# A fused attention and feed-forward block: groups 1 to 3 walk their matrix jobs in another order

### What does this kernel compute?

```
xn = layernorm(x)                              # x: (8, 2048, 512), no weights
# linear attention, 16 heads of 32
q, k, v = split(xn @ Wqkv.T + bqkv)
q = elu(q * scale) + 1;  k = elu(k * scale) + 1
kcs = cumsum(k, time);   kvcs = cumsum(k * v, time)
y = q * kvcs / clip(sum_over_head(q * kcs), 1e-3)
attn = y @ Wproj.T + bproj
# feed-forward with token shift
xr = mu_r * xn + (1 - mu_r) * xn_prev          # xn_prev: the row one step earlier
xk = mu_k * xn + (1 - mu_k) * xn_prev
ffn = sigmoid(xr @ W_r) * (relu(xk @ W_k) ** 2 @ W_v)
out = x + attn + ffn
```

### What does the change do?

The lists of ScalarE, VectorE and GpSimd for these groups are rearranged to match, and the helpers that find a job's bank and `ex` slot look it up by group. No operation is added or removed. The core of the diff:

```diff
@@ -33,10 +33,26 @@
         ("p", 0), ("p", 1), ("p", 2), ("p", 3)]
 NJ = len(JOBS)
 POS = {job: n for n, job in enumerate(JOBS)}
+
+
+LATER_JOBS = [("k", 0), ("v", 0), ("q", 0), ("f", 0), ("k", 1), ("v", 1), ("q", 1), ("f", 1), ("f", 2), ("f", 3),
+              ("k", 2), ("v", 2), ("q", 2), ("r", 0), ("w", 0), ("r", 1), ("k", 3), ("v", 3), ("q", 3),
+              ("w", 1), ("r", 2), ("w", 2), ("r", 3), ("w", 3),
+              ("p", 0), ("p", 1), ("p", 2), ("p", 3)]
+assert sorted(LATER_JOBS) == sorted(JOBS) and LATER_JOBS[-1] == JOBS[-1]
+
+
+def jobs_of(g):
+    return JOBS if g == 0 else LATER_JOBS
 FIRST = 4
 
 EX = 4
-EX_JOBS = [job for job in JOBS if job[0] in "kqfr"]
+EX_KINDS = "kqfr"
+EX_COUNT = CB * len(EX_KINDS)
+
+
+def ex_jobs_of(g):
+    return [job for job in jobs_of(g) if job[0] in EX_KINDS]
...
-        def ex_of(m, e):
-            return ex[:, EX_JOBS.index((m, e)) % EX]
+        def ex_number(g, m, e):
+            return EX_COUNT * g + ex_jobs_of(g).index((m, e))
+
+        def ex_of(g, m, e):
+            return ex[:, ex_number(g, m, e) % EX]
 
         def ex_free(eng, g, m, e):
 
-            before = len(EX_JOBS) * g + EX_JOBS.index((m, e)) - EX
+            before = ex_number(g, m, e) - EX
             if before >= 0:
-                m0, e0 = EX_JOBS[before % len(EX_JOBS)]
-                eng.wait_ge(ex_read[m0], CB * (before // len(EX_JOBS)) + e0 + 1)
+                g0, n0 = divmod(before, EX_COUNT)
+                m0, e0 = ex_jobs_of(g0)[n0]
+                eng.wait_ge(ex_read[m0], CB * g0 + e0 + 1)
 
         def bank(g, m, e):
-            return psum[:, (NJ * g + POS[m, e]) % RING]
+            return psum[:, (NJ * g + jobs_of(g).index((m, e))) % RING]
 
...
@@ -394,38 +414,36 @@
 
             for g in range(1, GROUPS):
                 times_q(g, 0)
-                times_q(g, 1)
-                if g < LAST:
-                    row_rstd(g + 1)
                 ka_low(g, 0)
                 y_low(g, 0)
+                times_q(g, 1)
+                if g < LAST:
+                    row_rstd(g + 1)
                 ka_low(g, 1)
+                y_low(g, 1)
                 ka_low(g, 2)
-                y_low(g, 1)
                 ka_low(g, 3)
                 xr_low(g, 0)
                 xr_low(g, 1)
                 xr_low(g, 2)
+                if g < LAST:
+                    edge(g + 1)
                 xr_low(g, 3)
                 times_q(g, 2)
-                if g < LAST:
-                    edge(g + 1)
+                y_low(g, 2)
+                add_x(g, 0)
                 times_q(g, 3)
-                y_low(g, 2)
+                add_x(g, 1)
                 y_low(g, 3)
-                add_x(g, 0)
+                add_x(g, 2)
                 if g < LAST:
                     xk_low(g + 1, 0)
-                    xk_low(g + 1, 1)
-                add_x(g, 1)
-                if g < LAST:
-                    xk_low(g + 1, 2)
-                    xk_low(g + 1, 3)
-                add_x(g, 2)
-                if g < LAST:
                     for c in range(CB):
                         xs_low(g + 1, c)
                 add_x(g, 3)
+                if g < LAST:
+                    for c in range(1, CB):
+                        xk_low(g + 1, c)
 
...
@@ -625,19 +643,19 @@
                 k_feature(g, 0)
                 v_evict(g, 0)
                 q_feature(g, 0)
+                half_relu(g, 0)
                 k_feature(g, 1)
+                ka_high(g, 0)
                 v_evict(g, 1)
+                y_high(g, 0)
                 q_feature(g, 1)
-                half_relu(g, 0)
                 half_relu(g, 1)
-                ka_high(g, 0)
-                y_high(g, 0)
                 half_relu(g, 2)
                 ka_high(g, 1)
-                xr_before(g, 0)
                 y_high(g, 1)
                 half_relu(g, 3)
                 ka_high(g, 2)
+                xr_before(g, 0)
                 ka_high(g, 3)
                 xr_before(g, 1)
                 xr_high(g, 0)
@@ -647,32 +665,36 @@
                 v_evict(g, 2)
                 xr_before(g, 3)
                 xr_high(g, 2)
+                xr_high(g, 3)
                 q_feature(g, 2)
-                xr_high(g, 3)
+                tanh(g, 0)
+                if g < LAST:
+                    mean_row(g + 1)
+                y_high(g, 2)
+                tanh(g, 1)
                 k_feature(g, 3)
+                if g < LAST:
+                    rstd_row(g + 1)
                 v_evict(g, 3)
                 q_feature(g, 3)
-                y_high(g, 2)
-                if g < LAST:
-                    mean_row(g + 1)
-                tanh(g, 0)
-                if g < LAST:
-                    rstd_row(g + 1)
+                if g < LAST:
+                    xk_before(g + 1, 0)
+                tanh(g, 2)
                 y_high(g, 3)
                 if g < LAST:
-                    xk_before(g + 1, 0)
-                tanh(g, 1)
-                for c in range(1, CB):
-                    if g < LAST:
-                        xk_before(g + 1, c)
-                        xk_high(g + 1, c - 1)
-                if g < LAST:
-                    xk_high(g + 1, CB - 1)
-                tanh(g, 2)
+                    xk_before(g + 1, 1)
+                    xk_high(g + 1, 0)
                 tanh(g, 3)
                 if g < LAST:
-                    for c in range(CB):
-                        xs_high(g + 1, c)
+                    xs_high(g + 1, 0)
+                    xk_before(g + 1, 2)
+                    xs_high(g + 1, 1)
+                    xk_high(g + 1, 1)
+                    xk_before(g + 1, 3)
+                    xs_high(g + 1, 2)
+                    xs_high(g + 1, 3)
+                    xk_high(g + 1, 2)
+                    xk_high(g + 1, 3)
 
...
@@ -884,45 +906,53 @@
                 k_whole(g, 0)
                 running_sums(g, 0)
                 q_whole(g, 0)
+                if g < LAST:
+                    row_stats(g + 1, 0)
+                    row_stats(g + 1, 1)
+                divide(g, 0)
+                ka_whole(g, 0)
                 k_whole(g, 1)
                 running_sums(g, 1)
-                divide(g, 0)
                 q_whole(g, 1)
                 if g < LAST:
-                    for t in range(TILES):
-                        row_stats(g + 1, t)
+                    row_stats(g + 1, 2)
+                    row_stats(g + 1, 3)
                     row_variance(g + 1)
-                ka_whole(g, 0)
+                ka_whole(g, 1)
                 divide(g, 1)
-                ka_whole(g, 1)
+                ka_whole(g, 2)
                 if g < LAST:
                     stats_transpose(g + 1)
-                ka_whole(g, 2)
                 ka_whole(g, 3)
                 token_shift(g, 0, xr_prev, VEC_MU_R, xr_done)
                 token_shift(g, 1, xr_prev, VEC_MU_R, xr_done)
                 k_whole(g, 2)
                 token_shift(g, 2, xr_prev, VEC_MU_R, xr_done)
+                token_shift(g, 3, xr_prev, VEC_MU_R, xr_done)
                 running_sums(g, 2)
-                token_shift(g, 3, xr_prev, VEC_MU_R, xr_done)
                 q_whole(g, 2)
-                k_whole(g, 3)
-                running_sums(g, 3)
                 divide(g, 2)
-                q_whole(g, 3)
+                mix(g, 0)
                 if g < LAST:
                     for c in range(CB):
                         centre(g + 1, c)
+                k_whole(g, 3)
+                if g < LAST:
+                    normalise(g + 1, 0)
+                    normalise(g + 1, 1)
+                running_sums(g, 3)
+                q_whole(g, 3)
+                if g < LAST:
+                    normalise(g + 1, 2)
+                    normalise(g + 1, 3)
+                mix(g, 1)
                 divide(g, 3)
                 if g < LAST:
-                    for c in range(CB):
-                        normalise(g + 1, c)
-                mix(g, 0)
-                if g < LAST:
-                    for c in range(CB):
+                    token_shift(g + 1, 0, xk_prev, VEC_MU_K, xk_done)
+                mix(g, 2)
+                if g < LAST:
+                    for c in range(1, CB):
                         token_shift(g + 1, c, xk_prev, VEC_MU_K, xk_done)
-                mix(g, 1)
-                mix(g, 2)
                 mix(g, 3)
                 finish(g, 0)
                 finish(g, 1)
...
                 else:
-                    m0, e0 = JOBS[before % NJ]
-                    pe.wait_ge(bank_read[m0], CB * (before // NJ) + e0 + 1)
+                    g0, n0 = divmod(before, NJ)
+                    m0, e0 = jobs_of(g0)[n0]
+                    pe.wait_ge(bank_read[m0], CB * g0 + e0 + 1)
...
```

(24 more changed lines are left out.)

### Where does the old version spend its time?

The page is one execution under the profiler, slowest core; times in us unless marked ns, Lnnn a source line. Parts: engine busy times, 40 slices in busy tenths (PEclk is TensorE's granted clock), DMA queues, the critical chain, the costliest instruction groups (busy, mean ns, idle before and its releaser), DMA issues.

```text
span 325.4 us, 4001 instructions; the slowest of 8 cores (322.1 to 325.4 us)
## 1 busy us (share of the span) xinstructions
PE 320.7 (99%) x1427; PEld 266.8 (82%) x1427; DVE 210.3 (65%) x311; ACT 162.2 (50%) x263; POOL 197.2 (61%) x180
## 2 busy tenths in 40 slices
PE   8999999999999999999999999999999999999996
PEld 5998888888888888888888888888888888888885
DVE  4779889999425977686325695689422586765112
ACT  2699798625524368536404438743802437842000
POOL 3776999999943278546850368735790318756410
PEclk9988898999999998999999998899999999999999
DMA  6999103230124042030025024040013200000002
GB/s 180 311 287 337 50 24 109 79 115 2 64 77 118 0 135 61 17 112 1 19 97 144 2 65 128 0 131 1 1 64 119 77 0 3 0 0 0 2 32 97
DMA packets 11475, 24.92 MB, mean 77 GB/s; under 512 B 1216, under 2 KB 1472, under 8 KB 10944
## 3 DMA queue, kind: packets, MB, share of 16 engines
q1 hardware_dynamic: 11456, 24.67, 24.6%
HBM read 20.46 MB, written 4.21 MB: 76 GB/s over the span
## 4 chain that ended last, share of the span: by engine, by line
PE 98%; DVE 0%; ACT 0%; issue 0%
PE psum L968 31%; PE psum L969 30%; PE psum L970 30%; PE psum L990 4%; PE psum L975 2%; PE psum L984 1%; PE psum L1057 0%; PE psum L1056 0%; PE psum L1055 0%; ACT pair_hi L439 0%; DVE ka_hi L806 0%; DVE res L937 0%
## 5 line engine op out<-in xcount | busy, mean ns | idle before, releaser
L968 PE MATMUL psum<-pair_hi,w_hi 128*128 128x512 f32 x304 | 120.9, 398 | 0.0
L969 PE MATMUL psum<-pair_lo,w_hi 128*128 128x512 f32 x304 | 120.9, 398 | 0.0
L970 PE MATMUL psum<-pair_hi,w_lo 128*128 128x512 f32 x304 | 120.8, 397 | 0.0
L970 PEld LDWEIGHTS psum<-pair_hi,w_lo 128*128 128x128 f32 x304 | 58.9, 194 | 12.3
L968 PEld LDWEIGHTS psum<-pair_hi,w_hi 128*128 128x128 f32 x304 | 58.9, 194 | 12.2
L969 PEld LDWEIGHTS psum<-pair_lo,w_hi 128*128 128x128 f32 x304 | 58.8, 194 | 12.2
L514 ACT ACTIVATE ex<-psum,vecs 128x512 f32<-128x512 f32 x32 | 24.8, 774 | 57.4 <-PE psum L970 57.4
L271 POOL TENSOR_TENSOR pair_lo<-pair_raw,pair_hi 128x512 fp32r<-128x512 f32 x32 | 42.4, 1343 | 10.5 <-ACT pair_hi L439 10.5
L772 DVE TENSOR_TENSOR_SCAN y_raw<-ones,carry,psum 128x512 f32<-128x512 f32 x32 | 39.2, 1268 | 0.6
L316 POOL COPY carry<-y_raw 128x2 f32<-128x2 f32 x16 | 3.5, 217 | 53.7 <-DVE y_raw L772 53.7
L319 POOL TENSOR_TENSOR y_raw<-y_raw,qq 128x512 f32<-128x512 f32 x16 | 20.9, 1309 | 20.6 <-DVE qq L779 19.7
(11 more groups left out here) (78 smaller groups left out, 492.8 us busy)
## 6 DMA issues: line engine op xcount, KB each, us to landing
res<-x_tok SPq DMA_DIRECT2D x16, 256.0 KB, 5.0
res<-x_t SPq DMA_DIRECT2D x4, 1024.0 KB, 5.6
out_t<-res SPq DMA_DIRECT2D x15, 256.0 KB, 2.0
w_raw<-weights SPq DMA_DIRECT2D x3, 1024.0 KB, 13.2
w_raw<-weights SPq DMA_DIRECT2D x2, 1536.0 KB, 21.3
xn<-x_t SPq DMA_DIRECT2D x6, 512.0 KB, 5.6
rows<-stat_rows SPq DMA_DIRECT2D x3, 512.0 KB, 4.4
w_raw<-weights SPq DMA_DIRECT2D x4, 256.0 KB, 5.8
```

The costliest lines, as they stand in the source:

```text
L968: pe.matmul(to, w_hi[:, n, c], hi[:, c], start=(c == 0), stop=False)
L969: pe.matmul(to, w_hi[:, n, c], lo[:, c], start=False, stop=False)
L970: return pe.matmul(to, w_lo[:, n, c], hi[:, c], start=False, stop=(c == CB - 1))
```

### What were the times without the change?

| | before |
|---|---|
| time, median of 2 runs (lowest to highest) | 327.91 us (327.85 to 327.96) |
| profiled execution: its time; span of its slowest core | 327.22 us; 325.4 us |
| span of the cores | 322.1 to 325.4 us |
| TensorE busy | 320.7 us, 99% of the span |
| TensorE weight loads (overlap the matmuls) | 266.8 us, 82% |
| VectorE busy | 210.3 us, 65% |
| GpSimd busy | 197.2 us, 61% |
| ScalarE busy | 162.2 us, 50% |

### Did it help?

The edit cost 0.62% of the run time.

| | before | after |
|---|---|---|
| median time (lowest to highest), same session | 327.86 us (327.40 to 328.37, 10 runs) | 329.61 us (329.31 to 330.05, 11 runs) |
| ratio, 95% interval | | 1.0062 (1.0049 to 1.0074) |
| profiled execution: its time | 327.22 us | 329.63 us |
| span of a core of die 0 (cores 0 to 3), median | 322.4 us | 327.7 us |
| span of a core of die 1 (cores 4 to 7), median | 325.3 us | 327.5 us |

A forecast was written before the change was run, and what follows sets the result against it. TensorE was taken to bound the kernel wherever the change acts. Waits of about 1.7 us in each of three groups, about 5 us, added to 327.9 gave 333 us; predicted 332.6 us, between 328.0 and 336.0.

The forecast's parts named there:

- which dependency breaks: From f3 to r0, six jobs (16.3 us) become three (8.2 us); banks, ex slots, y and next group's shifts keep several microseconds.
- the size of the wait at the full clock: At r0 in groups 1 to 3: xr chain 11.9 us against 10.2, TensorE stands about 1.7 us each, about 5 in all.
- r0 needs its fourth low part at 10.2 us: After f3, k2, v2 and q2 take 8.2 us; r0 needs xr's fourth low part 2.0 us later.
- 327.9 + 5: Whole kernel: the time before plus about 5 us of TensorE waits in three groups gives 333 us, 1.5% slower.
- The other way out that was named: Between f3 and r0: divide(1) delays last relu less, chain fits 10.2 us, time about 327.6 us; no separate chance given.

### Why the prediction missed: the wait was right, but it was added to a die that was already late

**The main cause** of the slowdown is the wait of TensorE for the shifted operand xr. In the new order r0 comes three jobs after f3, and the chain that makes xr from there (scale, add, round, subtract, four blocks one after the other, with other work between) ends 39.2 us into a group, while TensorE at the full clock is at r0's last quarter after 13.75 jobs of 2.72 us, at 37.4. On die 0 that costs 2.0 us in groups 1 and 2 and 1.0 in group 3, 5.0 us in all; on die 1, which sets the time, only 2.1 us of it are new, and the time grew by 1.75 us. Shown by experiment: with the xr operations first in the lists of the other three engines, in the same job order, the chain ended at 35.6 us and the kernel took 322.5 us, level with before (ratio 1.0022, 0.9982 to 1.0061), where the changed kernel took 328.3 in the same session, at a clock of 1.00 on every core; with only the f jobs moved and the r jobs in their old place TensorE waited for nothing new; with the fourth shift put back behind the running sums group 3 grew by a further 2.15 us on a core at the full clock.

**Right: which dependency breaks.** The prediction named f3 to r0 as the one that gets too short, and held banks, buffers, the y chain and the next group's operands to have slack. The trace after has no other new wait than the one for low parts of xr.

**Right: the size of the wait at the full clock, in all.** The prediction had the chain ready 11.9 us after f3 and TensorE in need of its last part after 10.2, so a wait of 1.7 us in each of three groups, about 5 us. Measured were 2.05, 1.99 and 0.99, in all 5.0 us. That the sum came out is in part luck, as two errors cancel: the first two are larger, by a chain of 12.0 us (39.2 - 27.2) and by the restart (0.11 us after each wait), and the third is smaller: in the last group the first shift ran 29.3 us into the group instead of 30.1, probably since VectorE has no statistics of a next group to take there (not tried). In executions of a later session in which no core's clock fell, the change cost 5.7 us: 328.3 against 322.5 us, ratio 1.0178 (1.0146 to 1.0211). Of that, 5.1 us stood on the median core (325.1 against 320.0 us), and the rest on single cores whose chain was a further 1.4 us late in group 1, after VectorE had waited about 3 us for rows of x.

**Wrong: "r0 needs its fourth low part at 10.2 us", and 327.9 + 5.** This is the step that failed: three waits priced at the full clock were added whole to the time of the slowest core. The price of 2.72 us a job was read from p jobs. But that core lay on die 1, whose granted clock before the change was 0.81 of full speed for 10 us behind the f jobs of groups 1 and 2: matmuls 0.263 us apart instead of 0.227, 3.15 us a job, and 1.5 us lost in each of these groups (77.6 against 76.16 us on die 0). The time before thus held 3 us already that die 0 did not have. At 3.15 us a job r0's last quarter is due up to 3.75 x 3.15 = 11.8 us after f3 (an estimate from these figures), and the chain comes at 12.0, so that hardly a wait is left to add there. After the change the low clock costs nothing of its own: the group lasts until the chain has come, 78.2 us on both dies, low clock or not. So die 1 grew by only 0.57 and 0.54 us in these groups and by 1.0 in group 3, where its clock was full before too: 2.1 us, near the 1.75 us of the measured times. Die 0 grew by the whole 5.0 us, most of which the time doesn't show, as it had 2.9 us to spare (322.4 against 325.3 us).

The sign of this was in the page before: cores at 322.1 to 325.4 us, and in its PEclk row an 8 in the slices from 122 to 130 us and from 195 to 211 us, just behind f3 of groups 1 and 2. The two facts were left out of the sum.

The Trainium skill, page "TensorE: Matmul & The Clock Gate", section on the HAM clock gate, describes a current limiter that takes a whole die to 13/16 of 2.4 GHz once three of its cores run dense matmuls. The level agrees: 0.81, and 512 columns in 0.263 us. The page also says that it holds while the load lasts, and there the traces differ: on die 1 the clock came back to 1.00 after some 10 us in a TensorE that was busy without a gap, die 0 kept 1.00 through the same jobs, and in the executions of the later session with 322.5 and 328.3 us no core fell at all.

**The other way out that was named**, a chain that fits after all because VectorE's division of y's block 1 holds up the last relu less, did not come: on core 0 the last relu of group 2, which stands ahead of xr's first operation in ScalarE's list, started at 197.67 us, 1.1 us after TensorE had gone on from f3 to k2 (196.53), behind the rounding of y's block 1, which had waited 1.95 us for that division.

**Still open.** On core 4 the low clock lasted 6.4 and about 4.1 us in the changed kernel's groups 1 and 2, instead of 10.3 and 10.7. In group 1 it set in later, at about 124 us instead of 119, ahead of the wait at 128, so the wait of that group didn't cause that part. So it took only some 0.6 and 0.3 us of the 2.0 us ahead of r0, and TensorE stood for the rest. Had it lasted its 10 us from there on, the part behind the wait would have cost about 0.6 and 0.9 us more (an estimate, from matmuls 0.263 instead of 0.227 us apart), and die 1 would have lost about 3.5 us and not 2.1. Whether the wait made the clock come back sooner, nothing here shows. In the session with the much lower clock a stand inside did not shorten such a stretch: in group 1 of core 4 it was over about 15.3 us after it had begun (by the spacing of the matmuls), with no stand in it when only the f jobs were moved and with one of 2.3 us when the fourth shift ran late.

### What carries over to other kernels?

A wait adds to the end only on the core that sets it. Before adding one to a measured time, compare the spans and the granted clock of all dies, and price the jobs of that very stretch on the slowest core: a loss that is already there (a lower clock) and a new wait in the same jobs overlap, and the larger one counts. When jobs are moved closer to what feeds them, the lists of the other engines must put that operand's operations first; here that alone was worth 5.7 us at the full clock. An operand with no slack left also hands other delays on: a late load that VectorE waited for reached TensorE, 1.4 us of it.

### What did the runs show of the hardware?

After a stand TensorE can come back at its lower level. In the kernel before with a wait added at each group start, core 4 stood 3.3 us before group 1 and then ran at a granted clock of 0.50 (1.2 GHz) for about 6 us, with 15 matmuls in 6 us instead of 26 (columns as above: the eighth figure is the clock):

```profile
91.00:95.00 4.00, 0.74 (x5) 0.28 (x3) 0.96 (x2) 0.00 (x0) 3.12 (x3) 0.89 0.17 66
95.00:98.00 3.00, 3.00 (x7) 2.42 (x8) 0.00 (x0) 0.00 (x0) 0.00 (x0) 0.50 0.23 87
98.00:101.00 3.00, 3.00 (x8) 2.32 (x8) 0.00 (x0) 0.45 (x1) 0.00 (x0) 0.50 0.91 261
```

With the fourth shift of xr put back behind the running sums, a stand of 2.30 us that ended at 215.1 us was followed by 0.50, too, while one of 2.39 us that ended at 297.1 us left the clock full (the next matmuls started 0.23 us apart). The waits of the change itself, 0.9 us and less, and the one of 1.4 us behind the late load didn't have this effect in the profiles read here: the clock after them was 0.81 or 1.00.
